# Softmax totals of an attention stage formed with queries on partitions, inverted there, and spread by products

**Trace summary.** How to read it: one execution, slowest core, us unless ns; L and a number is a source line. 1 busy time by engine, 2 the same in 40 slices (tenths; PEclk the granted TensorE clock), 3 DMA queues, 4 the chain that set the end, 5 groups by cost and what they waited for, 6 DMA issues and landing times.

```text
span 4042.6 us, 79879 instructions
## 1 busy us (share of the span) xinstructions
PE 3166.2 (78%) x28168; PEld 2092.2 (52%) x28168; DVE 3407.7 (84%) x8031; ACT 1429.5 (35%) x2690; POOL 1586.5 (39%) x996
## 2 busy tenths in 40 slices
PE   6778787787888878788667777777877787777777
PEld 3333343343333333343356676667766776677667
DVE  3777767777776877777689999999999999999998
ACT  0444444444444444444222223222333233222322
POOL 0544434444443443444343334333433344333431
PEclk7989999998999989999788888889888888889888
DMA  2111011011011101101100000000000000000000
GB/s 53 32 34 28 24 33 35 24 27 34 19 33 33 29 23 34 34 17 33 51 3 3 2 2 2 2 3 2 2 2 3 2 2 2 3 2 2 2 3 4
DMA packets 60384, 68.06 MB, mean 17 GB/s; under 512 B 23089, under 2 KB 33230, under 8 KB 59998
## 3 DMA queue, kind: packets, MB, share of 16 engines
q1 hardware_dynamic: 60190, 65.56, 6.4%
HBM read 10.45 MB, written 4.19 MB: 4 GB/s over the span
## 4 chain that ended last, share of the span: by engine, by line
DVE 31%; issue 13%; PE 6%; DVEq 1%; ACT 0%; DMA 0%; SPq 0%; ACTq 0%
DVE sided L1262 6%; DVE ranks L1188 5%; DVE row_hot L1269 4%; DVE tops L1183 3%; DVE vals L1277 3%; PE weight_ps L993 2%; PE key_ps L961 2%; DVE place L1201 2%; DVE block_hot L1250 2%; DVE match L1205 1%; DVE best L1196 1%; DVE expert L1216 1%; DVE cand L1191 1%; PE key_ps L962 0%; PE inner_ps L980 0%
## 5 line engine op out<-in xcount | busy, mean ns | idle before, releaser
L583 ACT ACTIVATE probs<-score 128x512 f32<-128x512 f32 (+3 forms) x1536 | 707.8, 489 | 814.0 <-PE score L441 436.5
L667 DVE TENSOR_REDUCE maxima<-wide 128x1 f32<-128x768 f32 (+6 forms) x704 | 686.9, 1023 | 206.3 <-PE wide L414 202.5
L258 POOL TENSOR_TENSOR sums<-sums,probs 128x1536 f32<-128x1536 f32 (+3 forms) x256 | 606.4, 2369 | 397.9 <-ACT probs L583 394.3
L993 PE MATMUL weight_ps<-sided,row_hot 128*128 128x64 f16 x8192 | 359.6, 206 | 427.3 <-DVE row_hot L1269 378.4
L438 PE MATMUL score<-stack 98*128 98x512 f16 (+3 forms) x1536 | 510.9, 350 | 115.5 <-ACT probs L583 105.5
L412 PE MATMUL wide<-stack 96*128 96x512 f16 (+3 forms) x1536 | 440.5, 363 | 190.5 <-DVE maxima L667 99.2
L993 PEld LDWEIGHTS weight_ps<-sided,row_hot 128*128 128x128 f16 x8192 | 321.0, 106 | 502.3 <-issue 241.2
L1063 ACT ACTIVATE vals<-inner_ps 128x512 f32<-128x512 f32 x512 | 305.6, 597 | 660.3 <-PE inner_ps L980 660.3
L1262 DVE TENSOR_TENSOR sided<-block_hot,weight 64x4096 f16<-64x4096 f16 x128 | 514.1, 4017 | 4.5
L1107 POOL CAST ranksf<-ranks 128x128 f32<-128x128 uint32 x64 | 23.5, 367 | 1175.3 <-DVE ranks L1188 1175.3
L980 PE MATMUL inner_ps<-xT,down 128*128 128x128 f32 x4096 | 480.9, 278 | 2.2 <-ACT vals L1063 2.2
(11 more groups left out here) (120 smaller groups left out, 4482.1 us busy)
## 6 DMA issues: line engine op xcount, KB each, us to landing
stack<-parts SPq DMA_DIRECT2D x768, 64.0 KB, 2.0
out_dram<-result SPq DMA_DIRECT2D x64, 64.0 KB, 1.5
down<-in_downT_dram SPq DMA_DIRECT2D x1, 2048.0 KB, 9.0
stack<-neg_parts SPq DMA_DIRECT2D x64, 8.0 KB, 1.8
x_next<-in_xT_dram SPq DMA_DIRECT2D x8, 116.0 KB
x_here<-in_xT_dram SPq DMA_DIRECT2D x8, 116.0 KB
peT<-in_peT_dram SPq DMA_DIRECT2D x1, 512.0 KB, 4.6
peb<-in_pe_dram SPq DMA_DIRECT2D x1, 512.0 KB, 5.7
```

Source lines behind the costliest of these rows:

```text
L258: unit_engine.tensor_tensor(dst, dst, src, ALU.add).then_inc(sem_done, 1)
L583: nc.scalar.activation(probs[u % RING][:, h, 0:w], score[h % 2][:, 0:w], ACT.Exp)\
L667: nc.vector.tensor_reduce(maxima[:, heads[0]:heads[0] + n, qt], src, AX_X, ALU.max)\
L993: mm = nc.tensor.matmul(weight_ps[:, k % 2, 2 * BLOCKS * s:2 * BLOCKS * (s + 1)], row_hot[:, t // NEAR, :, t % NEAR], sided[:, FAR * part ...
```

**Old kernel.**

| what | value |
|---|---|
| time, median of 3 | 4060.83 us (4047.49 to 4068.28) |
| the profiled execution | 4044.74 us, span 4042.6 us |
| PE busy | 3166.2 us, 78% of the span |
| PEld busy | 2092.2 us, 52% |
| DVE busy | 3407.7 us, 84% |
| ACT busy | 1429.5 us, 35% |
| POOL busy | 1586.5 us, 39% |
| mean granted clock of PE | 0.900 |

**Task.**

```python
    scores = jnp.einsum('bhsd,bhtd->bhst', Q, K)
    scores = jnp.where(causal[None, None], -jnp.inf, scores)
    A = jax.nn.softmax(scores, axis=-1)
    F = jnp.einsum('bhst,bhtd->bhsd', A, V)
    cat = jnp.transpose(F, (0, 2, 1, 3)).reshape(b, s, h * hd)
    return cat @ Wo.T + bo
```

**Patch.** The totals are now 16 products for each chunk with one column of ones, the sums as weights, so that 128 queries lie on the partitions and a total is one number (`total`). DVE inverts 128x16 numbers (`invert`). 16 products of the inverses, broadcast over 32 columns as weights, with the identity spread them over the rows of the heads (`spread`). ACT copies `mixed[c]` to `catT` (`evict_mix`), and DVE multiplies `catT` by the spread inverses in place (`normalise`). POOL adds the sums of all four heads and DVE none. The spread products stand at unit 1 of the next group (chunk 1) and unit 11 (chunk 0), the copies at units 1 and 5; the output map moves from unit 1 to unit 2.

```diff
-POOL_HEADS = 3
+SPREAD1_AT = 1
+SPREAD0_AT = 11
+EVICT1_AT = 1
+EVICT0_AT = 5
-OUT_AT = 1
+OUT_AT = 2
...
-    recip = sb("recip", [P, CHUNK], F32)
+    recip = sb("recip", [P, 2, CHUNK // P, HG], F32)
...
             pe.wait_ge(pool_sums, RING + 12 * n + (4, 12)[c])
-            pe.wait_ge(dve_sums, RING + 12 * n + (4, 12)[c])
-            for h in range(HG):
-                mm = nc.tensor.matmul(wide[buf][HD * h:HD * h + HD, 0:CHUNK], ones[:], sums[c][:, h, :],
-                                      start=True, stop=True)
+            for t in range(CHUNK // P):
+                for h in range(HG):
+                    mm = nc.tensor.matmul(wide[buf][:, HG * t + h:HG * t + h + 1], sums[c][:, h, P * t:P * (t + 1)],
+                                          ones[:, 0:1], start=True, stop=True)
             mm.then_inc(wide_full[buf], 1)
+        def spread(b, g, c, last):
+
+            buf, k = loop_use(b, g, f"spread{c}", last)
+            wait_empty(pe, buf, k)
+            pe.wait_ge(inverted, 2 * (GROUPS * b + g) + c + 1)
+            for t in range(CHUNK // P):
+                for h in range(HG):
+                    mm = nc.tensor.matmul(wide[buf][HD * h:HD * h + HD, P * t:P * (t + 1)],
+                                          recip[:, c, t, h:h + 1].broadcast_to([P, HD]), ident, start=True, stop=True)
+            mm.then_inc(wide_full[buf], 1)
...
+        def evict_mix(b, g, c):
+
+            act.wait_ge(mixes, RING + 12 * (GROUPS * b + g) + (4, 12)[c])
+            nc.scalar.copy(catT[:, g % GROUPS, CHUNK * c:CHUNK * (c + 1)], mixed[c][:]).then_inc(mixed_free[c], 1)
...
-                    add_up(pool, nc.gpsimd, pool_sums, b, g, u, 0, POOL_HEADS)
+                    add_up(b, g, u)
...
-            nc.vector.reciprocal(recip[:], wide[buf][:, 0:CHUNK]).then_inc(wide_free[buf], 1)
-            wait_read(dve, buf, k)
-            nc.vector.tensor_tensor(catT[:, g % GROUPS, CHUNK * c:CHUNK * (c + 1)], mixed[c][:], recip[:], ALU.mult)\
-              .then_inc(mixed_free[c], 1)
+            nc.vector.reciprocal(recip[:, c, :, :].rearrange("p t h -> p (t h)"), wide[buf][:, 0:HG * CHUNK // P])\
+              .then_inc(inverted, 1)
...
+            here = catT[:, g % GROUPS, CHUNK * c:CHUNK * (c + 1)]
+            nc.vector.tensor_tensor(here, wide[buf][:, 0:CHUNK], here, ALU.mult).then_inc(normalised[c], 1)
...
-                    if u >= 1:
-                        add_up(dve, nc.vector, dve_sums, b, g, u - 1, POOL_HEADS, HG)
```

More of the change, by code:

```diff
@@ L92, in iteration_uses @@
                 uses.append((g - 1, "total1"))
+            if u == SPREAD1_AT:
+                uses.append((g - 1, "spread1"))
             if u == OUT_AT and g == 0 and not first:
@@ L100, in iteration_uses @@
                 uses.append((g, "total0"))
-    return uses + [(GROUPS - 1, "total1"), (GROUPS - 1, "out")] * last
+            if u == SPREAD0_AT:
+                uses.append((g, "spread0"))
+    return uses + [(GROUPS - 1, "total1"), (GROUPS - 1, "spread1"), (GROUPS - 1, "out")] * last
 def attention(nc, ins, h1, outer):
@@ L175, in attention @@
     pool_sums = sem("pool_sums")
-    dve_sums = sem("dve_sums")
+    inverted = sem("inverted")
+    normalised = [sem(f"normalised{c}") for c in range(2)]
     mixed_free = [sem(f"mixed_free{c}") for c in range(2)]
@@ L235, in same_parity_before @@
         return 0 if b is None else 2 * b + (g + step) // 2
[L237 to L258, removed]
     def looped(eng, body):
@@ L465, in total, with skip_spread @@
             pe.wait_ge(pool_sums, RING + 12 * n + (4, 12)[c])
-            pe.wait_ge(dve_sums, RING + 12 * n + (4, 12)[c])
-            for h in range(HG):
-                mm = nc.tensor.matmul(wide[buf][HD * h:HD * h + HD, 0:CHUNK], ones[:], sums[c][:, h, :],
-                                      start=True, stop=True)
+            for t in range(CHUNK // P):
+                for h in range(HG):
+                    mm = nc.tensor.matmul(wide[buf][:, HG * t + h:HG * t + h + 1], sums[c][:, h, P * t:P * (t + 1)],
+                                          ones[:, 0:1], start=True, stop=True)
             mm.then_inc(wide_full[buf], 1)
+        def spread(b, g, c, last):
[7 more added lines that the diff above has]
+            mm.then_inc(wide_full[buf], 1)
+        def skip_spread(b):
+            buf, k = loop_use(b, -1, "spread1", False)
+            wait_empty(pe, buf, k)
+            pe.sem_inc(wide_full[buf], 1)
         def out_map(b, g, last):
@@ L479, in out_map @@
                 if P * t % CHUNK == 0:
-                    pe.wait_ge(mixed_free[P * t // CHUNK], 1 + GROUPS * (image + 1))
+                    pe.wait_ge(normalised[P * t // CHUNK], GROUPS * (image + 1))
                 cols = slice(P * t, P * (t + 1))
@@ L510, in body @@
                         total(b, g - 1, 1, last)
+                    if u == SPREAD1_AT and is_first(b) and g == 0:
+                        skip_spread(b)
+                    elif u == SPREAD1_AT:
+                        spread(b, g - 1, 1, last)
                     if u == OUT_AT and g == 0 and not is_first(b):
@@ L521, in body @@
                         total(b, g, 0, last)
+                    if u == SPREAD0_AT:
+                        spread(b, g, 0, last)
                 mix(b, g, len(UNITS) - 1)
@@ L524, in body @@
                 total(b, GROUPS - 1, 1, last)
+                spread(b, GROUPS - 1, 1, last)
                 out_map(b, GROUPS - 1, last)
@@ L579, in body @@
                     act.wait_ge(pool_sums, 12 * n + u + 1)
-                    act.wait_ge(dve_sums, 12 * n + u + 1)
                     for h in range(HG):
@@ L588, in body @@
                         deviate(b, -1)
+                    if u == EVICT1_AT and not (is_first(b) and g == 0):
+                        evict_mix(b, g - 1, 1)
+                    if u == EVICT0_AT:
+                        evict_mix(b, g, 0)
                     if u == PROJECT_AT and two:
@@ L592, in body @@
             if last:
+                evict_mix(b, GROUPS - 1, 1)
                 deviate(b, GROUPS - 1)
@@ L599, in _, with add_up @@
     def _(pool):
+        def add_up(b, g, u):
+            c, kt = UNITS[u]
+            q0, w = unit_span(c, kt)
+            n = GROUPS * b + g
+            at = q0 - CHUNK * c
+            src = probs[u % RING][:, :, 0:w]
+            dst = sums[c][:, :, at:CHUNK]
+            if kt == 0:
+                return
+            pool.wait_ge(exponentials, 2 + 48 * n + HG * (u + 1))
+            if kt == 1:
+                if not (is_first(b) and g == 0):
+                    pool.wait_ge(inverted, 2 * n + c - 1)
+                before = probs[(u - 1) % RING][:, :, :]
+                if at:
+                    pool.sem_inc(passed, 1)
+                    nc.gpsimd.tensor_scalar(sums[c][:, :, 0:at], before[:, :, 0:at], 1.0, None, ALU.mult)
+                nc.gpsimd.tensor_tensor(dst, before[:, :, at:CHUNK], src, ALU.add).then_inc(pool_sums, 2)
+            else:
+                pool.wait_ge(pool_sums, RING + 12 * n + u)
+                nc.gpsimd.tensor_tensor(dst, dst, src, ALU.add).then_inc(pool_sums, 1)
         def body(b, last):
@@ L613, in _ @@
         dve.sem_inc(exponentials, 2)
-        for start_free in (mixes, pool_sums, dve_sums):
+        for start_free in (mixes, pool_sums):
             dve.sem_inc(start_free, RING)
@@ L681, in split_maxima, with invert, normalise, skip_normalise @@
                                            ALU.mult, ALU.subtract).then_inc(wide_free[buf], 1)
-        def normalise(b, g, c, last):
-            n = GROUPS * b + g
+        def invert(b, g, c, last):
             buf, k = loop_use(b, g, f"total{c}", last)
             dve.wait_ge(wide_full[buf], k + 1)
-            nc.vector.reciprocal(recip[:], wide[buf][:, 0:CHUNK]).then_inc(wide_free[buf], 1)
-            wait_read(dve, buf, k)
-            nc.vector.tensor_tensor(catT[:, g % GROUPS, CHUNK * c:CHUNK * (c + 1)], mixed[c][:], recip[:], ALU.mult)\
-              .then_inc(mixed_free[c], 1)
+            nc.vector.reciprocal(recip[:, c, :, :].rearrange("p t h -> p (t h)"), wide[buf][:, 0:HG * CHUNK // P])\
+              .then_inc(inverted, 1)
+            dve.wait_ge(inverted, 2 * (GROUPS * b + g) + c + 1)
+            dve.sem_inc(wide_free[buf], 1)
+        def normalise(b, g, c, last):
+            buf, k = loop_use(b, g, f"spread{c}", last)
+            dve.wait_ge(wide_full[buf], k + 1)
+            dve.wait_ge(mixed_free[c], GROUPS * b + g + 2)
+            here = catT[:, g % GROUPS, CHUNK * c:CHUNK * (c + 1)]
+            nc.vector.tensor_tensor(here, wide[buf][:, 0:CHUNK], here, ALU.mult).then_inc(normalised[c], 1)
+            dve.wait_ge(normalised[c], GROUPS * b + g + 1)
+            dve.sem_inc(wide_free[buf], 1)
+        def skip_normalise(b):
+            buf, k = loop_use(b, -1, "spread1", False)
+            dve.wait_ge(wide_full[buf], k + 1)
+            dve.sem_inc(wide_free[buf], 1)
         def centre(b, g, last):
```

(10 more changed lines are left out.)

**Outcome.** The kernel now needs 3.8% more time.

The changed kernel takes 4211.52 us, median of 4 runs (4204.46 to 4223.94), against 4058.61 us before, here the median of 4. The ratio is 1.0381, 95% interval 1.0343 to 1.0419: slower by 153 us. The profiled execution took 4204.46 us, with a span of 4202.7 us.

What follows compares the result with a forecast made beforehand. PE's work and waits bound the attention; 9.2 + 1.0 - 2.5 - 1.2 - 2.2 - 1.5 = 2.8 us a group, 90 us in 32, shaded to 70, gave 4130 us, range 4010 to 4240.

Steps and rivals of the forecast that it cites:

- The spreads: PE in the attention: each spread is four sets like one of 0.43 us, 1.6 us, for two chunks a group.
- PE's waits for it at the row maxima and their transpose: Attention: PE's waits for the row maxima are 3.1 us a group, of which 2.5 come back.
- The wait for the stacked operands: Attention: chunk 1's total and spread stand ahead of this PE wait and should fill it, hiding 2.2 us a group.
- The waits for ACT: Attention: about 1.5 us a group of PE's waits for ACT would hide some of the added work.
- I take 4.1 us, 3.0 more: PE's price for a total in the attention: 32 full-weight instructions take 4.1 us, where 8 in four strips took 1.06.
- 38 us back at the projections: Attention: a reciprocal no longer holds the buffer that the next projection wants, saving PE about 1.2 us a group.
- their wait for a buffer: Attention, unit 11: the spread waits about 1 us a group for the buffer of the queries' projection.
- The way to the other side: Attention: fast weight loads and no DVE waits put the sum about 1.5 us a group below zero; faster had chance 0.24.

**Why the direction was right and the size was not.**

**The cause.** The change is slower because of its totals with one column: by their 32 weight loads each, which the prediction had priced, and by a fall of PE's granted clock, which it had not. In all, the change lost 153 us (4211.52 against 4058.61 us). With three quarters of their products left out the kernel took 3959.83 us, 252 us less than the changed kernel. With all products kept but 128 columns in place of one, the same 32 weight loads a total, and nothing else changed but which columns the inversion reads, it took 4016.94 us against 4211.52 us: 195 us less, more than the whole loss of 153 us. The granted clock of the attention was 0.97 against 0.85. In the changed kernel 58 of the 64 totals begin at 1.00, and the clock falls to 0.50 inside 49 of them and within 1 us behind the other 9; with 128 columns it falls in or behind none of the 58 that begin so. The lower of the two levels (1.2 and 2.4 GHz) then holds in a total and for some microseconds behind it: in the changed kernel a total of 32 instructions took 6.93 us at 0.50 and 3.68 us at 1.00. The Trainium skill, page "TensorE: Matmul & The Clock Gate", part 1, names the same two levels; the traces agree (0.50 and 1.00). The clock's share of the loss is an estimate only, since 0.97 lies above the 0.92 of the kernel before: if the time went with the mean clock in proportion, the way from 0.85 to 0.92, 7/12 of that from 0.85 to 0.97, would be worth some 114 of the 195 us. No run holds the clock at 0.92 with all 32 loads.

**The whole account.** With the four-strip totals and the large reciprocals put back, no spreads, and the rest of the change kept, the kernel took 3945.09 us, 116 us less than before. The compact totals and the spreads therefore cost 266 us together (4211.52 - 3945.09): 195 us that wider products give back and 72 us that remain with them (4016.94 - 3945.09). The spreads are the smaller part: the kernel with a quarter of the products keeps them, spends about as much of PE's time on totals as the one with four strips (70.5 and 71.5 us) at the same granted clock (0.92), and takes only 15 us more.

**Right: PE, not DVE, decides.** The prediction said that PE's own work and its waits set the time, and that DVE's relief counts only where PE waits for it. DVE lost 560 us of work and PE's waits for it at the row maxima and their transpose fell by 90 us in the attention (98.8 to 27.9 and 42.1 to 23.2); 80 were predicted. The wait for the stacked operands was filled as predicted (68 us of 70). The waits for ACT fell by 34 us (48 predicted).

**Wrong: no term for the clock, and so the price of a total.** The step that failed is "I take 4.1 us, 3.0 more" for a total, in a sum without a term for a change of PE's clock. The prediction had two paces at hand, 0.13 and 0.22 us an instruction; it put the slower one down to few columns and went by the faster. At a granted clock of 1.00 that price was close, if a little high: a total took 3.68 us. But only 9 of the 64 totals ran at 1.00 from start to end. The mean was 4.8 us (306.0 us for 64), at a mean granted clock of 0.75 in the totals, so the term was 237 us, not 192. One-column instructions took 0.115 us at 1.00 and 0.217 us at 0.50: the difference was the clock, not the columns. And the clock reached beyond the totals. The value projection and the products with the values became longer by 25 us each, and had no term at all. The prediction also gave PE 38 us back at the projections, where a reciprocal no longer holds the buffer; they became 22 us longer. That term fails without the clock as well: with three quarters of the products left out, and the clock back at 0.92, the projections took 148.0 us against 143.1 before.

**Smaller misses.** The spreads cost 72 us (102 predicted) and their wait for a buffer 20 us (32 predicted). With them the terms of the prediction, as measured, add up to 237 + 72 + 20 - 90 + 22 - 68 - 34 = 159 us, against 90 in its sum, which it shaded to 70; the kernel lost 153. What the other lines gained and lost about cancels.

**The way to the other side** was to open if weight loads passed at 0.11 us and PE lost all its waits for DVE; then the kernel would take 4010 us. At a granted clock of 1.00 the loads nearly do so (0.115 us with one column, 0.117 us with 128), but the waits fell by 90 us and did not go. That the kernel with 128 columns came out at 4016.94 us, near the 4010 named, is no proof of that path: it got there with a granted clock of 0.97, above that of the kernel before, and the prediction did not name the clock.

**What to carry to other kernels.**

Price a product by its weight loads as well as by its columns, and look at the granted clock of the stretch: here 32 full loads for 32 columns took 4.8 us where 4096 columns in four strips took 1.1 us, and their neighbours slowed with the clock. When a step is moved to an engine to relieve another, time the parts apart: moving the sums and the copies alone gained 116 us, and the compact totals and spreads lost 266 us. Columns that nobody reads can pay for themselves if they hold the clock, which only the clock's record shows.

**What the runs showed of the hardware.**

More work made PE faster: with 128 columns a product the 64 totals took 246.9 us, with one column 306.0 us. A busy PE in the profile does not say that the clock stays: in the changed kernel PE was busy without a gap from 160.0 to 165.6 us, and the granted clock fell from 1.00 to 0.50 in that time. What in the one-column products lets it fall was not taken apart further; the runs show that 128 columns with the same loads keep it up.

A sequence of full f32 weight loads follows the granted clock: with one column, 0.115 us an instruction at 1.00 and 0.217 us at 0.50, in the same kernel. The Trainium skill, page "TensorE: Matmul & The Clock Gate", section "LDWEIGHTS (loading the stationary operand)", gives one formula by the number of columns, from which an estimate for 128 is 107 ns; the traces come near it only at 1.00.

In the setup of the kernel before, f32 products of 32 columns with full weights passed at 0.22 us, and the view reads a granted clock of 1.00 from 14 to 34 us. That 1.00 is no measurement: the trace's records of the clock begin at 49.2 us, and the view counts a time without a record as 1.00. So the clock of those products is not known. The pace is that of 0.50 in the changed kernel, and the first record, at 49.2 us, is 1.00; behind it, at 51.98 us, the value projection passed at 0.13 us.

ACT's exponential of 128x512 took 0.60 us in all five kernels, and DVE's reciprocal of 128x512 out of PSUM 3.36 us in both that had it. DVE's other operations are less even: in the kernel with the large reciprocals put back, the multiplication of 128x512 with both operands in SBUF took between 0.68 and 1.74 us; what lengthens it was not tested.
